# Another order of work in the text stage, and 128-column moves with early loads in the class stage

**Profile.** The page is one execution under the profiler, slowest core; times in us unless marked ns, Lnnn a source line. Parts: engine busy times, 40 slices in busy tenths (PEclk is TensorE's granted clock), DMA queues, the critical chain, the costliest instruction groups (busy, mean ns, idle before and its releaser), DMA issues. The chain is left out here.

```text
span 1965.2 us, 35921 instructions
## 1 busy us (share of the span) xinstructions
PE 1440.5 (73%) x10613; PEld 1084.0 (55%) x10613; DVE 1434.3 (73%) x3132; ACT 1247.0 (63%) x3008; POOL 449.0 (23%) x1032
## 2 busy tenths in 40 slices
PE   6888579888888728684444444428999959999967
PEld 6888467777777616462111111115555538888857
DVE  5777555566556648688999999978889857878840
ACT  2555433233333228597999999967999946777741
POOL 6111100000000000022333333334667610101100
PEclk9888789999999868896555555558999979999976
DMA  7666300000000013263111111112333362222200
GB/s 189 183 183 184 132 1 1 10 10 10 10 10 7 4 43 103 90 252 113 33 34 34 34 34 34 34 35 77 104 99 97 103 197 64 77 64 79 69 28 4
DMA packets 88257, 140.99 MB, mean 72 GB/s; under 512 B 12457, under 2 KB 69756, under 8 KB 88066
## 3 DMA queue, kind: packets, MB, share of 16 engines
q1 hardware_dynamic: 86049, 137.99, 24.0%
q0 software_dynamic: 1536, 1.90, 0.4%
q10 hardware_dynamic: 608, 0.31, 0.1%
HBM read 94.36 MB, written 45.80 MB: 71 GB/s over the span
## 5 line engine op out<-in xcount | busy, mean ns | idle before, releaser
L1346 PE MATMUL rw_ps<-rw_qk 32*128 32x273 bf16 x768 | 138.0, 404 | 231.5 <-DVE rw_sums L1381 139.0
L1415 ACT ACTIVATE rw_ps<-rw_ps,rw_nb 128x273 f32<-128x273 f32 x608 | 290.6, 524 | 15.4 <-POOL rw_nb L1313 14.1
L1374 DVE TENSOR_REDUCE rw_nm<-rw_ps 128x2 f32<-128x546 f32 x448 | 292.3, 696 | 10.8 <-PE rw_ps L1346 10.8
L1706 ACT ACTIVATE pr_e<-pr_ps 128x819 f32<-128x819 f32 x288 | 233.8, 854 | 33.5 <-PE pr_ps L1650 26.1
L1346 PEld LDWEIGHTS rw_ps<-rw_qk 32*128 32x128 bf16 x768 | 39.6, 99 | 329.9 <-DVE rw_sums L1381 154.1
L1782 DVE TENSOR_SCALAR pr_p<-pr_e 128x822 bf16<-128x822 f32 x288 | 175.6, 647 | 26.2 <-ACT pr_e L1706 14.2
L1415 ACT ACTIVATION_READ_ACCUMULATOR rw_ps<-rw_ps,rw_nb 128x1 f32 x608 | 164.1, 270 | 0.0
L1650 PE MATMUL pr_ps<-pr_q,raw_tiles 128*128 128x273 bf16 x864 | 151.6, 285 | 12.5 <-DMA pr_q<-kept_QK 12.1
L343 PE MATMUL im_psx<-im_weff,im_xt 120*128 120x193 f32 x784 | 145.1, 351 | 21.3 <-DMA im_xt<-in_xcol 20.6
L343 PEld LDWEIGHTS im_psx<-im_weff,im_xt 120*128 120x128 f32 x784 | 143.0, 207 | 22.1 <-DMA im_xt<-in_xcol 21.1
L1313 POOL TENSOR_TENSOR rw_nb<-rw_nm,c_sc 128x2 f32<-128x2 f32 x448 | 86.0, 194 | 268.4 <-DVE rw_nm L1374 268.4
(11 more groups left out here) (380 smaller groups left out, 3585.9 us busy)
## 6 DMA issues: line engine op xcount, KB each, us to landing
im_xt<-in_xcol SPq DMA_DIRECT2D x49, 480.0 KB, 10.7
kept_QK<-qk_qko SPq DMA_DIRECT2D x32, 411.0 KB, 2.8
rw_qk<-kept_QK SPq DMA_DIRECT2D x32, 411.0 KB
raw_tiles<-kept_QK SPq DMA_DIRECT2D x128, 51.4 KB, 1.8
pr_q<-kept_QK SPq DMA_DIRECT2D x32, 205.5 KB, 2.5
qz_yt<-kept_Y SPq DMA_DIRECT2D x32, 204.8 KB
out_hin<-kept_H SPq DMA_DIRECT2D x26, 252.0 KB, 3.2
out<-out_out SPq DMA_DIRECT2D x26, 252.0 KB, 3.0
```

The costliest lines, as they stand in the source:

```text
L1346: ins = pe.matmul(ps[:, bank + c, 0:N], qk[r, s, 0, g, t * 128:(t + 1) * 128], qk[r, s, 1, g, 0:N], start=True, stop=True)
L1374: v.tensor_reduce(nm[:, s, columns(pair)], ps[:, bank:bank + w, 0:N], AX.X, ALU.max, negate=True).then_inc(maxed, 1)
L1415: ins = act.activation(scores, scores, ACT.Exp, bias=nb[:, s, i:i + 1], scale=alpha, accum_out=zz[s][:, i:i + 1])
L1706: act.activation(e[:, w % 3, :, 0:N], ps[:, 3 * at:3 * at + 3, 0:N], ACT.Exp, scale=alpha).then_inc(exp_done[at], 1)
```

**Starting point.**

| what | before |
|---|---|
| median of three runs | 1958.97 us |
| profiled execution / its span | 1966.95 us / 1965.2 us |
| TensorE busy, 360 to 410 us (text), granted clock | 44.37 of 50 us, 0.96 |
| TensorE busy, 410 to 460 us (text), granted clock | 43.43 of 50 us, 0.93 |
| VectorE busy in the same two stretches | 31.65 and 28.90 of 50 us |
| all waits of TensorE, 240 to 712 us | 69.1 us |
| of these, on the turned embedding / the scaled attention | 6.3 us / 5.7 us |
| mean TensorE clock of the execution | 0.822 |

**Computes.**

```python
# text stage, for each sample
x = emb[tokens] + pos_encoding
q, k, v = heads(x @ wq + bq), heads(x @ wk + bk), heads(x @ wv + bv)
weights = softmax(q @ k.T / sqrt(16))
h1 = layer_norm(x + (weights @ v) @ wo + bo, gamma1, beta1)
h  = layer_norm(h1 + relu(h1 @ w1 + b1) @ w2 + b2, gamma2, beta2)
# the next stage also needs y = _layernorm(h) and its largest absolute value

# class stage, for each of 6 class tokens i; PAIRS[i] holds two pairs of experts
eouts = [gelu(tok @ A1_W[a] + A1_b[a]) @ A2_W[c] + A2_b[c] for a, c in PAIRS[i]]
gate  = softmax(tok @ G_W[i])          # the larger of two is kept
out_i = sum(out * gate_kept)
```

**Change tried.** In the text stage the order of TensorE, ScalarE and VectorE is another. The turned embedding and the turned hidden layer go through the ring, two slots each. The next group's embedding is turned, and its first query and key tiles are made, inside the attention of the current group. The hidden layer stands between the halves of the scores. ScalarE copies the values out of PSUM and writes the last normalized output (`yo`); GpSimd adds the value bias. VectorE subtracts the maxima in one instruction a half instead of four, and the work of the two norms is spread between the scores, sums and scalings.

In the class stage the small inputs are loaded by the output stage, behind its expert weights. In the first expert layer each matmul moves 128 neighbouring columns, of which 64 (as two strips of 32) or 96 are read afterwards.

```diff
+                def take_qkv(n):
+                    take_k(n, 3, 0)
+                    take_k(n, 4, 1)
+                    take_k(n, 5, 2)
+                    take_q(n, 6, 1)
+                    take_values(n)
+                    take_q(n, 7, 2)
...
+                    if more:
+                        take_x(n + 1)
+                        take_q(n + 1, 2, 0)
+                    take_attention(n)
...
+                with act.Fori(0, TGROUPS - 3) as it:
+                    take_qkv(it + 2)
+                    hidden(it * 16 + 32)
+                    output(it)
+                    attention(it + 2, True)
...
+                def ring_turns(src, base):
+                    ring_free(base, 1)
+                    for k in range(2):
+                        turn(src, 4 + k, k).then_inc(ring_mm, 1)
+                def turn_x(n):
+                    pe.wait_ge(x_ready, n + 1)
+                    ring_turns(xg_all, ring(n))
+                def qk_tile(n, slot, kind, k):
+                    ring_tile([wqk[:, h, kind, k * 128:k * 128 + 128] for h in range(2)], xT, ring(n), slot)
+                def first_queries(n):
+                    pe.wait_ge(ring_taken, ring(n) + 2)
+                    qk_tile(n, 2, 0, 0)
+                def first_keys(n):
+                    if not (isinstance(n, int) and n == 0):
+                        pe.wait_ge(attn_ready, n * 2 - 1)
+                    qk_tile(n, 3, 1, 0)
+                def rest_of_qkv(n):
+                    qk_tile(n, 4, 1, 1)
+                    qk_tile(n, 5, 1, 2)
+                    qk_tile(n, 6, 0, 1)
+                    for b in range(TG):
+                        last = project(xT, wv, 2 + b // 2, b)
+                    last.then_inc(v_mm, 1)
+                    qk_tile(n, 7, 0, 2)
+                def scores(n, un):
+                    pe.wait_ge(ring_taken, ring(n) + (8 if un == 0 or (isinstance(n, int) and n == 0) else 16))
+                    if un == 0:
+                        pe.wait_ge(vr_ready, n + 1)
+                        if not (isinstance(n, int) and n == 0):
+                            pe.wait_ge(wo_used, n)
+                    for j in range(4):
+                        for b in range(2):
+                            at = (2 * un + b) * NTXT
+                            for g in range(3):
+                                c = (b * 3 + g) * NTXT
+                                last = pe.matmul(ps[0:NTXT, 4 * un + j, c:c + NTXT],
+                                                 qT[:, g, at:at + NTXT], kT[:, j, g, at:at + NTXT],
+                                                 start=True, stop=True, skip_group_check=True)
+                    last.then_inc(s_mm, 1)
+                def hidden(g, base):
                     pe.wait_ge(h1_ready, g + 1)
-                    turn(h1_all, 0, h1_turned)
-
-                def hidden(g, base, first):
-                    pe.wait_ge(h1T_ready, g + 1)
+                    ring_turns(h1_all, base)
+                    pe.wait_ge(ring_taken, base + 2)
                     for f in range(FT):
-                        ring_tile([w1[:, h, f * 128:(f + 1) * 128] for h in range(2)], h1T, base, f, first)
+                        ring_tile([w1[:, h, f * 128:(f + 1) * 128] for h in range(2)], h1T, base, 2 + f)
...
+                def attention(n, more):
+                    turn_exponentials(n, 0)
+                    turn_exponentials(n, 1)
+                    if more:
+                        pe.wait_ge(pT_ready, n * 2 + 1)
+                        turn_x(n + 1)
+                    values(n, 0)
+                    values(n, 1)
+                    if more:
+                        first_queries(n + 1)
                     pe.wait_ge(attn_ready, n * 2 + 2)
-                    turn(attn_all, 2, a_turned)
+                    turn(attn_all, 2, 0)
+                    turn(attn_all, 3, 1).then_inc(a_turned, 1)
+                    if more:
+                        first_keys(n + 1)
                     pe.wait_ge(aT_ready, n + 1)
                     for b in range(TG):
                         last = project(aT, wo, b // 2, b)
                     last.then_inc(wo_mm, 1)
+                def step(n, more):
+                    rest_of_qkv(n)
+                    scores(n, 0)
+                    hidden(n - 1, n * 16)
+                    scores(n, 1)
+                    pe.wait_ge(s_less_max, n * 2 + 1)
+                    second(n * 16 + 8)
+                    attention(n, more)
...
+                def less_max(n, un):
+                    s = ps[0:NTXT, 4 * un:4 * un + 4, 0:U * NTXT].rearrange("p j (c k) -> p j c k", c=U)
+                    ve.wait_ge(s_mm, n * 2 + (un + 1))
+                    chain(ve.tensor_reduce(mx[:, un, :, :], s, AX.X, ALU.max))
+                    ve.tensor_tensor(e[:, un, :, :, :], s, mx[:, un, :, :].unsqueeze(3).to_broadcast([NTXT, 4, U, NTXT]),
+                                     ALU.subtract).then_inc(s_less_max, 1)
...
+                def step(n, more, out):
+                    first_norm(n - 1, n - 2 if out else None)
+                    less_max(n, 0)
+                    if more:
+                        embed(n + 1)
+                    less_max(n, 1)
+                    if out:
+                        largest(n - 2)
+                    sums(n, 0)
+                    take_second(n - 1)
+                    sums(n, 1)
+                    second_norm(n - 1)
+                    second_scaled(n - 1)
+                    scale(n, 0)
+                    chain(ve.tensor_tensor(h1n[:, :, :], h1n[:, :, :], wide(gam2), ALU.mult))
+                    scale(n, 1)
+                    stored(n - 1)
...
+def load_class_inputs(sp, T, C):
+    cl, loaded = C["cl"], C["class_loaded"]
+    for a in range(3):
+        for e in range(2):
+            sp.dma_start(cl["hin"][B * a:B * a + B, e, :], T["H"].rearrange("(b n) d -> b n d", b=B)[:, 2 * a + e, :]
+                         ).then_inc(loaded, 16)
+    sp.dma_start(cl["b1"][:, :], T["a1b"]).then_inc(loaded, 16)
+    sp.dma_start(cl["gw"][:, :, :], T["gw"]).then_inc(loaded, 16)
+    sp.dma_start(cl["bp"][:, :], T["rows"][0, 8 * D:9 * D].partition_broadcast(3 * B)).then_inc(loaded, 16)
+    for e in range(2):
+        sp.dma_start(cl["a2b"][:, 0, e, :], T["a2b"][3 + e, :].partition_broadcast(3 * B)).then_inc(loaded, 16)
+        for a in range(3):
+            sp.dma_start(cl["a2b"][B * a:B * a + B, 1, e, :], T["a2b"][a, :].partition_broadcast(B)).then_inc(loaded, 16)
...
                 sp.dma_start(C["a1"][:, :, :], T["a1"]).then_inc(C["experts_loaded"], 16)
                 sp.dma_start(C["a2"][:, :, :], T["a2"].rearrange("(k p) d -> p k d", p=128)).then_inc(C["experts_loaded"], 16)
+                load_class_inputs(sp, T, C)
...
-                        src, dst = ps[:, 4 + n % 4, 0:E * P], hid[:, pair, f, :]
+                        src, dst = ps[:, 4 + n % 4, :], hid[:, pair, f, :]
                         if pair == 0:
                             split = lambda t: t.rearrange("p (e a b) -> p a e b", e=E, a=A)
                             for a in range(A):
-                                ins = act.activation(split(dst)[:, a, :, :], split(src)[:, a, :, :], ACT.Gelu,
+                                both = src[:, a * 128:a * 128 + E * P].rearrange("p (e x) -> p e x", e=E)[:, :, 0:B]
+                                ins = act.activation(split(dst)[:, a, :, :], both, ACT.Gelu,
                                                      bias=b1[:, a * FT + f:a * FT + f + 1])
                         else:
                             for e in range(E):
                                 x = (3 + e) * FT + f
-                                ins = act.activation(dst[:, e * P:(e + 1) * P], src[:, e * P:(e + 1) * P], ACT.Gelu,
+                                ins = act.activation(dst[:, e * P:(e + 1) * P], src[:, e * 160:e * 160 + P], ACT.Gelu,
                                                      bias=b1[:, x:x + 1])
...
-                        out4 = ps[:, 4 + n % 4, 0:E * P]
-                        split = lambda t: t.rearrange("p (e a b) -> p a e b", e=E, a=A)
+                        out4 = ps[:, 4 + n % 4, :]
                         for x in range(A if pair == 0 else E):
                             ex = x if pair == 0 else 3 + x
                             for k in range(2):
                                 w = C["a1"][:, k, ex * F + f * 128:ex * F + (f + 1) * 128]
                                 if pair == 0:
-                                    dst, src = split(out4)[:, x, :, :], split(yT[:, k, :])[:, x, :, :]
+                                    dst, src = out4[:, x * 128:x * 128 + 128], yT[:, k, x * B:x * B + 128]
                                 else:
-                                    dst, src = out4[:, x * P:(x + 1) * P], yT[:, k, x * P:(x + 1) * P]
+                                    dst, src = out4[:, x * 128:x * 128 + 128], yT[:, k, x * 64:x * 64 + 128]
```

(239 more changed lines are left out.)

119 lines of the change are left out of this document (73 added, 46 removed).

**Effect.** Faster: a run takes 3.8% less time than it did.

The kernel after takes 1888.02 us (median of four runs, 1887.69 to 1892.9) against 1961.88 us before (four runs). The ratio is 0.9624, with a 95% interval of 0.9589 to 0.9658: 3.8% faster, by about 74 us. The profiled execution took 1887.69 us, its span is 1885.9 us. The profiled execution of the kernel before took 1966.95 us, 5 us above its median, so differences between the two traces come out about 5 us larger than those between the medians.

A forecast was written before the change was run, and what follows sets the result against it. TensorE was taken to set the order in the text stage, and the small loads to hold up the class stage. 1959 - 29 - 9 - 8 = 1913, less a few us for the clock: 1910 us, range 1887 to 1932.

The forecast's parts named there:

- the text stage's gain: Text stage: the new order of TensorE, ScalarE and VectorE gains 29 us.
- The waits: TensorE, text stage: 11.4 + 8.1 + 6.6 + 6.3 + 5.7 = 38 us of waits go, about 9 us come in.
- The new waits: Text stage: TensorE waits for ScalarE's last tile ahead of each score half, 1 to 1.5 us a group, about 9 us.
- the wait for the turned hidden input: TensorE, text stage: this wait, 13.8 us over the eight groups, stays.
- The clock: Text stage: a few us less if the denser stage keeps its clock, taking the sum from 1913 to 1910 us.
- VectorE has room, so its extra order costs little: Text stage: VectorE's added fixed order costs little; the opposite case, 8 us or more a group, ends at 1980 us.
- The class stage: Class stage: early small loads give 9 us in the sum, wider moves in the first expert layer 8 us.
- the small loads early: Class stage start: everything waits for the small loads until 1903.58; 8.8 us of VectorE's wait go.
- wider moves: Expert layers: clock returns some 5 us into the first, about 10 us there, 2.5 us in the second; chance 0.65, so 8 us.
- 128 columns did fit behind the weight loads: First expert layer: pace about 215 ns an instruction at 64 or 96 columns, so 128 should fit behind weight loads.

**Why the prediction was right, and which terms were off.**

The prediction said 1910 us, 1887 to 1932, faster with 0.88. The measured time, 1888.02 us, is at the very edge of that range: the direction and the stages were right, and the text stage's gain was put at half of what it is (29 us; the stage ended 61.8 us earlier). That the time still lies inside, by 1 us, is owed to the width of the range and not to the sum.

**The main cause.** The new order of the text stage takes away TensorE's pauses and, with them, the fall of its clock behind them. With the new text stage alone the kernel took 1906.8 us against 1966.91 us, about 59 of the 74 us. In the trace of the whole change the stage ends 61.8 us earlier, 60.6 us of it in seven groups of the loop. TensorE is idle there for 13.4 instead of 51.3 us, 37.9 us less, and busy with the same work for 321.8 instead of 344.6 us, 22.8 us less, since the granted clock is 0.99 instead of 0.95.

**The waits (forecast 38 us off, 9 us new, 29 us net; measured 37.9 us net).** The forecast was that the waits on the values, the exponents' input, the turned attention, the turned embedding and the scaled attention go; in the seven groups of the loop they did, 36.6 us. The new waits, ahead of the two halves of the scores, came to 9.5 us in seven groups. One term was mis-sized, the wait for the turned hidden input (the output of the first norm), of which the forecast said that its 13.8 us stay: they fell to 4.5 us, which is the 9 us between forecast and measurement. Before, ScalarE was still busy with a key tile when the input was turned (turned at 403.68, copied from 404.68 us), and in the new order it had been idle for 4.12 us when it took the copy at 431.95 us. This is read from one group of each trace; no run moved this wait alone.

**The clock (forecast "a few us"; measured about 20 us).** This is the step that failed. TensorE's 22.8 us less of busy time are the upper bound of what the clock gave; 1 minus clock, times busy time, summed over 2 us stretches, gives 18.3 us. The profile before had it: granted clock 0.93 to 0.96 in the text stage. The forecast took that for a small loss of speed, but it was a full fall to 1.2 GHz behind a pause, in stretch after stretch. That it is a cost of its own was shown with matmuls that nobody reads, put into the pauses of the kernel before: more work in the same order, 1955.25 instead of 1966.91 us. In the trace before, the clock was at 0.50 behind a pause of 2.8 us; in the loop of the new kernel, where no pause of TensorE is longer than 0.8 us, it stayed at 1.00. But the length of one pause is not the whole of it: behind a pair of pauses of 0.71 and 0.82 us the clock fell in one group of the kernel before (0.60 at 446 us) and stayed at 1.00 in another (502 us), and what decides stays open. The Trainium skill, "TensorE: Matmul & The Clock Gate", section "HAM oscillation — how this bites in real kernels", tells of a kernel in which waits of about 3 to 5 us for DMA between bursts of matmuls made each next burst start at the low clock, again in every round of the loop. The traces here agree in kind, and shorter pauses, of 2.8 us and less, were enough.

**Which part of the order carries it.** With the hidden layer moved back ahead of both halves of the scores, the new kernel took 1932.45 us, 44 us more; the text stage ended 44.9 us later, so more than half of its 61.8 us were gone. With the values given back from ScalarE and GpSimd to VectorE it took 1919.3 us, 31 us more, and the stage ended 28.8 us later. Together that is more than the 61.8 us, so the two are not shares to be added. The early query and key tiles and VectorE's new order had no run of their own; what each is worth is not shown. With the hidden layer first, TensorE stood 3.8 us in each group at the norm's result; with the values on VectorE 3.1 us at the values. In both the clock fell behind the pause, and cost about 20 and 12 us more by the sum over 2 us stretches. The forecast that "VectorE has room, so its extra order costs little" held for the order that was made; these two runs show that it depends on what TensorE has to do meanwhile.

**The class stage (forecast 17 us; measured 20.0 us in the trace, 17.5 us with this part alone).** With the small loads early, the stage's first matmul came 7.6 us sooner after the output stage's last store, forecast 8.8. For the clock the forecast gave 0.65 that wider moves bring it back some 5 us into the first expert layer, and so put 12.5 us at 8; it came back after about 3 us and gave 12.4. The first layer went from 25.9 to 14.9 us, 11.0 us for the forecast 10, and the second layer gained 1.4 us for the forecast 2.5. With 64 and 96 columns again, and the loads still early, the layer took 25.9 us at granted clock 0.50 throughout, and the kernel 1901.99 us: the columns did it. And 128 columns did fit behind the weight loads: while the clock was still low, the new kernel ran 12 matmuls in 2 us (clock 0.53), the kernel before 49 in 10 us. Why wider moves bring the clock back, these runs don't show.

**Given back.** The forecast had nothing for the early loads. Their issues wait behind the expert weights, 19.47 us for the first six, and the third group's input comes later; the output stage grew by 2.3 us. It took 299.5 to 300.4 us in the traces of three kernels without the early loads and 302.4 to 303.5 us in five with them.

**What to carry to other kernels.**

- Where TensorE sets the pace, count a pause in a loop more than once when the granted clock is under 1.00 in that stretch: the pause, and the matmuls behind it at half speed. Here the second part was 0.6 of the first with the whole new order (22.8 us beside 37.9), and 0.7 to 0.8 in the runs that put one pause back (12.2 beside 16.6, 19.7 beside 23.8). Read the clock in stretches of 2 us, since a mean of 0.95 can hide falls to 0.50.
- Put a block that is ready early between two blocks whose inputs come late. Here the first half of the scores ahead of the hidden layer covers the wait for the first norm, worth 44 us on 1888.
- In a layer where weight loads take nearly all of the time (25.72 of 25.89 us here), wider moves can be free and can bring the clock back: 128 columns instead of 64 and 96 took it from 25.9 to 14.9 us.

**What was not expected of the hardware.**

- A layer in which TensorE shows as busy 6.00 of 6 us stayed at granted clock 0.50 for all its 25.9 us with 64 and 96 columns. With 128 columns it was at 1.00 after 3 us. Busy time in the profile did not tell which.
- A product of VectorE with two inputs from SBUF, which takes 0.95 us before (77 x 768), takes 2.45 us in six of eight groups after. One began at 427.51, while GpSimd added the value bias from 427.16 to 429.15 us (timeline of the kernel after):

```profile
427.16 1.99 POOL L554 TENSOR_TENSOR tx_v<-tx_vr,c_tx_rows 77x768 f32<-77x768 f32 x1 [1.19 <-ACT tx_vr L608]
...
427.51 2.45 DVE L911 TENSOR_TENSOR tx_h1n<-tx_h1n,c_tx_rows 77x768 f32<-77x768 f32 x1
...
431.35 0.68 PEld L683 LDWEIGHTS tx_ps<-c_ident,tx_h 96*128 96x128 f32 x8
```

  The Trainium skill, "SBUF — State Buffer", section "Who interferes with whom", says that a VectorE instruction with two SBUF inputs contends with a GpSimd instruction that reads SBUF. The traces agree: the two products that GpSimd's addition does not overlap took 0.96 and 0.95 us (286.66 and 615.21), and with the values on VectorE, where GpSimd's addition is gone, all eight took 0.95 to 0.96 us. It cost nothing in this group: the next instruction of VectorE ended at 430.95, and TensorE came for the hidden input at 431.35 us. That is 0.4 us of slack.
- The issue of a small transfer can itself take long: the first six small loads took 19.47 us to issue behind the expert weights, where the same six took 2.66 us in the class stage before. The kernel before has the same at this place: its next issue behind the weights, of one load, took 11.21 us (1599.64 to 1610.85).
